# The last stage's narrow matmuls with repeated columns, and a new order of the key folding around them

## What was changed

The `variances` matmul takes all 128 columns of ones where it took one, and VectorE reads the first column of each group. `fold_keys` repeats its 32 columns four times, in four banks where it had two, and `copy_m` takes the first 32 of each 128 columns in two copies. `scatter` repeats its 32 columns up to three times (`COPIES`), and each next matmul overwrites what the repeats of the one before wrote beyond its own columns. The order on TensorE changes too: the last two variances go ahead of the first and second `fold_keys`, and all four matmul pairs of `gel(1)` go behind both first similarities. ScalarE's order follows. On VectorE the two copies of M move behind other steps of the same chain.

```diff
--- before.py
+++ after.py
@@ -342,10 +342,6 @@
 
         PO = [B7[:, 0:D], S1[:, 0, 0:D]]
 
-        def m_bank(n):
-
-            return [PT0, PT1][n // 2]
-
         def fold_bank(n):
 
             return [PT0, PT1, B6, B7][n][:]
@@ -899,11 +895,9 @@
                                          ABANK(j).rearrange("p (n t c) -> p c t n", t=2, c=2 * EHI),
                                          ACT.Copy).then_inc(s["a_evac"], 1)
             gelus(0)
-            gelus(1, 0, 1)
             sim_evac(0, 0)
-            gelus(1, 1, 3)
             sim_evac(0, 1)
-            gelus(1, 3)
+            gelus(1)
             efs(0)
 
             def pair(i, more):
@@ -1210,15 +1204,15 @@
 
                 pe.wait_ge(s["prod_ready"], n + 1)
                 for g in range(4):
-                    mm = nc.tensor.matmul(fold_bank(n)[:, g:g + 1], prod[:, n, P * g:P * g + P], ones[:, 0:1], start=True, stop=True)
+                    mm = nc.tensor.matmul(fold_bank(n)[:, P * g:P * g + P], prod[:, n, P * g:P * g + P], ones[:], start=True, stop=True)
                 mm.then_inc(s["var_done"], 1)
 
             def fold_keys(n):
 
                 pe.wait_ge(s["keys_ready"], n + 1)
-                pe.wait_ge(s["vps_ready"], 1 + n // 2)
                 for g in range(4 * n, 4 * n + 4):
-                    mm = nc.tensor.matmul(m_bank(n)[:, NKEYS * (g % 8):NKEYS * (g % 8) + NKEYS], wqT[:, g, :], keysS[:, g, :], start=True, stop=True)
+                    mm = nc.tensor.matmul(fold_bank(n)[:, P * (g % 4):P * (g % 4) + P], wqT[:, g, :],
+                                          keysS[:, g, None, :].to_broadcast([KD, P // NKEYS, NKEYS]), start=True, stop=True)
                 mm.then_inc(s["m_done"], 1)
 
             def sims_bias(i, xy):
@@ -1260,18 +1254,15 @@
             project(3)
             variances(1)
             gel(0, 6, EHI)
+            variances(2)
             fold_keys(0)
-            variances(2)
-            gel(1, 0, 2)
+            variances(3)
             fold_keys(1)
-            variances(3)
             sims(0, 0)
-            gel(1, 2, 4)
             fold_keys(2)
-            gel(1, 4, 6)
             fold_keys(3)
-            gel(1, 6, EHI)
             sims(0, 1)
+            gel(1)
 
             def codes_t(i):
 
@@ -1290,8 +1281,10 @@
                     else:
                         later(pe, s["a_evac"], i * 8 + j - 1)
                     for n in range(16):
-                        mm = nc.tensor.matmul(ABANK(j)[:, 32 * n:32 * n + 32], U[j // 4][:, :, 16 * (j % 4) + n],
-                                              RS[:, :, :, :, 16 * j + n].rearrange("p t a v -> p (t a v)"), start=True, stop=True)
+                        copies = min(COPIES, 16 - n)
+                        mm = nc.tensor.matmul(ABANK(j)[:, 32 * n:32 * n + 32 * copies], U[j // 4][:, :, 16 * (j % 4) + n],
+                                              RS[:, :, :, :, 16 * j + n].rearrange("p t a v -> p (t a v)")[:, None, :]
+                                              .to_broadcast([P, copies, 32]), start=True, stop=True)
                     mm.then_inc(s["a_done"], 1)
 
             def combine(i):
@@ -1820,7 +1813,7 @@
 
                 part = slice(4 * n, 4 * n + 4)
                 dve.wait_ge(s["var_done"], n + 1)
-                nc.vector.tensor_scalar(vps[:, part], fold_bank(n)[:, 0:4], 0.0, BN_EPS, ALU.max, ALU.add).then_inc(s["vps_ready"], 1)
+                nc.vector.tensor_scalar(vps[:, part], fold_bank(n).rearrange("p (g c) -> p g c", g=4)[:, :, 0], 0.0, BN_EPS, ALU.max, ALU.add).then_inc(s["vps_ready"], 1)
 
             def scaled_keys(n):
 
@@ -1832,9 +1825,11 @@
 
             def copy_m(half):
 
-                dve.wait_ge(s["m_done"], 2 * half + 2)
-                width = XYW
-                nc.vector.tensor_copy(M[:, width * half:width * half + width], m_bank(2 * half)[:, 0:width]).then_inc(s["m_copied"], 1)
+                for n in range(2 * half, 2 * half + 2):
+                    dve.wait_ge(s["m_done"], n + 1)
+                    cp = nc.vector.tensor_copy(M[:, XYW // 2 * n:XYW // 2 * n + XYW // 2].rearrange("p (g k) -> p g k", g=4),
+                                               fold_bank(n).rearrange("p (g c) -> p g c", g=4)[:, :, 0:NKEYS])
+                cp.then_inc(s["m_copied"], 1)
 
             products(0)
             products(1)
@@ -1845,9 +1840,9 @@
             scaled_keys(0)
             query_vars(2)
             scaled_keys(1)
-            copy_m(0)
             query_vars(3)
             scaled_keys(2)
+            copy_m(0)
             scaled_keys(3)
             assert links.value == FOLD_END, links.value
 
@@ -1868,10 +1863,11 @@
                         last = nc.vector.max(t8[:, xy, g, :], scores)
                     tops = links.mark(last)
                     if xy == 0:
+                        links.wait(tops, apart=True)
+                        key_indices(0, slice(0, TH // 2))
                         if i == 0:
                             copy_m(1)
-                        links.wait(tops, apart=True)
-                        key_indices(0, slice(0, TH))
+                        key_indices(0, slice(TH // 2, TH))
                 links.wait(tops, apart=True)
                 for c0, c1, a0, a1, b1 in ((0, 2 * TOPK, 0, 2, TOPK), (2 * TOPK, CAND, 2, TOPK, 2)):
                     last = nc.vector.tensor_tensor(sums[:, :, c0:c1].rearrange("p g (a b) -> p g a b", b=b1),
@@ -2058,6 +2054,7 @@
 
 XYW = PKH * NKEYS
 SUMS_AT, SUMS_MARK = 4, 3
+COPIES = 3
 
 
 def sim_count(i, xy):
```

## The program it belongs to

```python
q = einsum('bnd,de->bne', x, w_q)                      # 16 groups of 128 columns
q = (q - mean(q)) * rsqrt(var(q) + BN_EPS) * bn_gamma + bn_beta
q = q.reshape(b, n, 2, H, KD).transpose(2, 0, 1, 3, 4)
sim = einsum('pbnhd,hkpd->pbnhk', q, keys)              # 2 halves x 8 heads x 32 keys
sx, ix = top_k(sim[0], 8)
sy, iy = top_k(sim[1], 8)
...                                                     # best 8 of the 64 sums, indices, softmax of the scores
h = gelu_new(einsum('bnd,bnhkd->bnhk', x, down_embed[indices]))
h = softmax(scores) * h
out = einsum('bnhk,bnhkd->bnd', h, up_embed[indices])
x = x + tanh(g_ffn[1]) * out
```

## Baseline

| what | value |
|---|---|
| median of 3 runs | 747.68 us |
| the profiled execution's own time | 747.24 us |
| its span, slowest core (core 1) | 745.4 us |
| spans of the other cores | 724.4 to 740.2 us |
| PE busy over the span | 630.5 us (85%) |
| DVE busy over the span | 554.0 us (74%) |
| ACT, POOL busy over the span | 433.9 us, 414.1 us |
| mean granted TensorE clock, core 1 | 0.917 |
| chain of waits: PE, DVE, issue | 67%, 16%, 9% |

### Profiler output for the unedited kernel

One profiled execution on the slowest core, in us unless ns is written; L12 is line 12 of the kernel. 1 busy time (PEld: TensorE's weight loads), 2 busy tenths in 40 slices (PEclk: granted clock), 3 DMA queues, 4 the chain that ended last, 5 costly groups with the idle time before them and its releaser, 6 DMA issues.

```text
span 745.4 us, 20620 instructions; the slowest of 8 cores (724.4 to 745.4 us)
## 1 busy us (share of the span) xinstructions
PE 630.5 (85%) x6352; PEld 555.6 (75%) x6352; DVE 554.0 (74%) x2056; ACT 433.9 (58%) x1126; POOL 414.1 (56%) x666
## 2 busy tenths in 40 slices
PE   4999999999996319999999489999999999882457
PEld 3788878778774319999999468888888888662456
DVE  2788888888885535666666378889888888469995
ACT  2888777777773104444444167878787888332331
POOL 5343666666667455555454366778877773310614
PEclk9999999999998559999999789999999999995565
DMA  4213133120000012223225112222111110000000
GB/s 89 54 41 89 45 80 76 46 64 17 22 18 10 8 28 62 72 73 69 69 67 64 43 51 58 78 71 76 47 30 32 29 33 5 1 0 1 0 1 15
DMA packets 38429, 32.31 MB, mean 43 GB/s; under 512 B 9024, under 2 KB 32323, under 8 KB 38323
## 3 DMA queue, kind: packets, MB, share of 16 engines
q1 hardware_dynamic: 30960, 21.33, 10.7%
q0 software_dynamic: 6368, 8.89, 5.7%
q10 hardware_dynamic: 995, 0.77, 0.4%
HBM read 23.79 MB, written 7.18 MB: 42 GB/s over the span
## 4 chain that ended last, share of the span: by engine, by line
PE 67%; DVE 16%; issue 9%; ACT 3%; POOL 2%; another core or an unknown queue 1%; DMA 1%; SPq 1%; DVEq 0%; ACTq 0%; POOLq 0%
PE S L972 14%; PE S L1159 9%; PE B L1170 9%; PE B L1011 7%; PE PT L989 6%; PE B L1027 3%; PE B L1005 2%; PE B L952 2%; PE B L962 2%; PE PT L986 2%; PE B L1019 2%; DVE E L1418 2%; DVE i L1862 1%; PE B L953 1%; DVE U L1975 1%
## 5 line engine op out<-in xcount | busy, mean ns | idle before, releaser
L972 PE MATMUL S<-Kbd,G 128*128 128x308 f32 x512 | 163.4, 443 | 2.2 <-ACT G L748 1.9
L748 ACT ACTIVATE G<-B,bq 32x128 f32<-32x128 f32 x256 | 92.0, 359 | 61.9 <-PE B L962 54.0
L621 POOL DMA_INDIRECT Xg<-x_rows,order x71 | 72.2, 1018 | 67.5 <-PE PT L1148 57.5
L1418 DVE TENSOR_TENSOR E<-S,mx 128x512 f32<-128x512 f32 (+1 forms) x256 | 108.6, 466 | 0.2
L972 PEld LDWEIGHTS S<-Kbd,G 128*128 128x128 f32 x512 | 89.2, 194 | 23.6 <-issue 4.7
L1407 DVE TENSOR_REDUCE mx<-S 128x8 f32<-128x616 f32 x128 | 100.1, 782 | 6.7 <-PE S L972 5.9
L778 ACT ACTIVATE PTs<-PT 128x512 f32<-128x512 f32 (+1 forms) x192 | 94.3, 522 | 15.2 <-PE PT L989 6.0
L756 ACT ACTIVATE E<-E 128x616 f32<-128x616 f32 x128 | 91.8, 717 | 6.5 <-DVE E L1418 2.6
L1011 PE MATMUL B<-Vbd,PTs 128*64 128x18 f32 x2048 | 81.5, 211 | 4.0 <-issue 2.9
L1011 PEld LDWEIGHTS B<-Vbd,PTs 128*64 128x64 f32 x2048 | 72.5, 139 | 13.2 <-issue 5.4
L989 PE MATMUL PT<-ident,E 128*128 128x128 f32 x512 | 78.5, 275 | 3.5 <-issue 2.3
(11 more groups left out here) (237 smaller groups left out, 1284.9 us busy)
## 6 DMA issues: line engine op xcount, KB each, us to landing
y_rows<-ysb SPq DMA_DIRECT2D x71, 64.0 KB
w<-in_w SPq DMA_DIRECT2D x16, 256.0 KB
ctxT<-in_ctxT SPq DMA_DIRECT2D x64, 58.0 KB
X<-in_x SPq DMA_DIRECT2D x8, 256.0 KB, 4.0
x_rows<-shared SPq DMA_DIRECT2D x32, 64.0 KB
Xg<-x_rows,order POOLq DMA_INDIRECT x71
id_rows<-ids,row_u POOLq DMA_INDIRECT x64
YG<-y_rows,slot_i POOLq DMA_INDIRECT x64
```

Source lines behind the costliest of these rows:

```text
L621: nc.gpsimd.indirect_dma_start(out=Xg[b % NX][:], out_offset=None, in_=x_rows, in_offset=bass.IndirectOffsetOnAxis(ap=order[:, b:b + 1], a ...
L748: cp = nc.scalar.activation(QZ[tile.par][rows, q, :], B6[rows, 0:P], ACT.Identity, bias=bq[l][rows, 0:1])
L972: mm = nc.tensor.matmul(SB[b][:, q % 2, 0:QH * LK], QZ[tile.par][:, q, :], Kbd[tile.par][:].rearrange("p h k -> p (h k)"), start=True, sto ...
L1418: sub = nc.vector.tensor_tensor(e, sc[:, :, :, k0:k1], mq[:, :, :, None].to_broadcast([P, 2, QH, k1 - k0]), ALU.subtract)
```

## On the chip

The kernel now needs 1.9% more time.

The changed kernel takes 762.5 us (median of 4 runs) against 746.6 us for the kernel before; the ratio is 1.0189 with a 95% interval of 1.0124 to 1.0254. The profiled execution took 764.05 us, its slowest core (core 3) spans 762.2 us, and the mean granted clock of that core is 0.906. PE's busy time went from 630.5 to 660.8 us.

A forecast was written before the change was run, and what follows sets the result against it. The prediction took TensorE to bound the last stage during the fold, then VectorE almost to the end, with TensorE's scatter and combine last. Fold +0.8 and combine -1.7 gave -0.9 us on 747.7: 746.8 us, range 743.5 to 750.5.

The forecast's parts named there:

- neither a higher clock nor the repeats should change the scatter's pace: Scatter: 14 matmuls a microsecond at clock 1.00 and 0.50, so a higher clock or repeats should change its pace little.
- VectorE bounds the stage behind the fold: Last stage: after TensorE's fold, up to 662 us, VectorE carries the chain almost to the end, picking keys and one-hots.
- With three times the columns the clock stays at 2.4 GHz in the scatter: Scatter: the clock fell from 1.00 to 0.50 under narrow matmuls; with three times the columns it should stay at 2.4 GHz.
- A combine at full clock gives 1.7 us back: Combine: starting at full clock, its first part falls from 3.75 to 2.36 us or less, its second a little: -1.7 us.
- The fold costs 0.8 us: Fold: the second picks come 0.8 us later, entering the sum as +0.8 us.
- 0.3 us on each widened group of matmuls: Fold: four variance matmuls of 128 columns cost between 0.87 and 1.18 us, about +0.3 us per group.
- the first similarities 0.9 us later: Fold: six widened groups, +1.8 us, less one gel pair, -0.97 us, put first similarities and VectorE's first picks 0.9 us later.
- the second copy of M delay the picks behind it by 0.8 us: Fold: the second copy waits behind half the index searches; 2.0 us on to evacuated second similarities; second picks 0.8 us later.
- The slower case: Scatter: repeats fail to hold the clock, cost +1.6 us; with fold +0.8 and picks another 1 us late, 751 us; slower 0.12.

## Review

### Why the prediction was wrong

The main cause of the loss is the scatter's repeats. Its 32 moving columns are read from places 256 bytes apart, each further column costs some 1.6 ns at either clock, and with up to three copies a bank of 16 matmuls takes 3.06 us where it took 1.54 us. With one copy put back and all the rest of the change kept, the kernel took 744.0 us against 747.7 for the kernel before (ratio 0.9957, 0.991 to 1.0004); with the three copies as the only change it took 758.1 us against 743.0 (ratio 1.0198). With three copies kept but 32 neighbouring columns read in place of the right ones (so with other weights as the result), a bank took 1.46 us; no run changed the distance and kept the values.

Point by point:

- **The step that failed: neither a higher clock nor the repeats should change the scatter's pace.** The prediction read 14 matmuls a microsecond at both clocks from the windows and put the repeats at nothing. (The 14 count those that run in a window; some 10 start, one every 96 ns.) That the pace is the same at both clocks shows that TensorE's own clock does not set it, and not that a matmul has room for more columns. What sets it, at this stride, is the reading of the columns, and that goes with their number: 1.54, 2.31 and 3.06 us a bank for up to one, two and three copies. Where the columns lie in SBUF does not come up in the prediction. The Trainium skill's page "SBUF — State Buffer", section "Door 1: The DMA port swizzle", says that SBUF has lines of 16 bytes and that every access which crosses to a new line pays a penalty, so that 2-byte elements can be strided for free only within 8 of them. Here each column of 2 bytes lies on a line of its own. The trace agrees in direction: 191 ns a matmul with scattered columns against 91 ns with adjacent ones.
- **VectorE bounds the stage behind the fold: true before, no longer after.** On the slowest core of the kernel before only five of the last eight banks are on the chain of waits. At 3.06 us a bank all eight are, and on the mean of the cores the part from the second codes to the end goes from 27.8 to 38.6 us, 10.8 of the 11.7 us by which the stage grew. The first scatter, hidden behind the second choice before, now delays it: 33.7 to 36.3 us.
- **With three times the columns the clock stays at 2.4 GHz in the scatter: it did not.** It fell at 734.0 us, 6 us into a scatter of 25 us whose matmuls came half as often as before. With adjacent columns, three copies and 91 ns a matmul it stayed at full through the last scatter on all eight cores, while with one adjacent copy, and the same values read, it fell on all eight. So the idea held in the run in which the columns were cheap to read.
- **A combine at full clock gives 1.7 us back: that clock was not there.** The prediction took the second part of the kernel before, 2.36 us, for one at full clock, but the clock rose only within it, at 741.8 us. A part wholly at 2.4 GHz takes 1.80 us, the second of the changed kernel. Its first part still takes 3.75 us at 1.2 GHz, so the two take 5.55 us against 3.75 + 2.36 = 6.11 us. In the run with three adjacent copies the clock was full when the combine began and fell 1.2 us later, behind a pause of TensorE, and the two parts took 2.67 + 2.78 = 5.45 us.
- **The fold costs 0.8 us: mis-sized.** The prediction put 0.3 us on each widened group of matmuls and had the first similarities 0.9 us later. A group of four variances takes 0.89 us with 128 adjacent columns of ones against 0.87 us with one, a group of four folded keys 0.89 us against 0.81 or 0.82 us, and the first similarities start 12.6 us after the first similarity bias against 12.8. The prediction also had the second copy of M delay the picks behind it by 0.8 us. On the slowest core that copy ends 17.9 us after the bias against 17.8, and the second similarities start at 18.1 us in both kernels. They then take 1.64 us against 1.03, as the clock falls to 1.2 GHz in them; on core 2 of the changed kernel, at full clock, they take 1.10 us. VectorE starts the second picks at 20.4 us against 20.3, since in the kernel before it was busy with index searches until then. From the first bias to the codes the changed kernel takes 34.2 to 34.8 us where the cores of the kernel before at full clock take 34.6 or 34.7.
- **Overlooked: on some cores the fold ran at half clock.** Only the slowest core was looked at, and its fold was at full clock; cores 3 and 5 took 40.7 and 40.9 us for this part. With the wide fold no core of six profiles took over 36.3 us. This makes most of the 2.0 us by which the stage is shorter than before once the scatter is narrow again (36.2 to 34.6 us of it). That width and not the new order does it was not tried by itself.
- **The slower case, repeats that cost 20 ns a matmul on five banks,** had the right place and too small a price: it was 95 ns, on eight banks.

The repeats add 13.7 us to the mean stage and the fold's part takes 2.0 us off, which makes the 11.7 us of the two profiles. The medians differ by 762.5 - 746.6 = 15.9 us. On the slowest cores of the two profiles the stage took 109.6 against 98.8 us, and it began 6.0 us later in the changed kernel (650.7 us against 644.6 at the latest); 10.8 + 6.0 us is the whole difference of their spans, 762.2 - 745.4 us. The two other profiles with three scattered copies do not show the late start (641.0 and 643.6 us at the latest). What came ahead of the stage is the same code, and why that core was late is open.

### What to carry to other kernels

Widening these matmuls from 32 to 96 columns was free with the columns side by side and doubled their time with the columns 256 bytes apart. So before repeating a moving operand, look at the distance of its elements in SBUF, and not only at the width and the clock. A pace that is the same at both levels of TensorE's clock says that this clock is not the limit, and does not say that there is room. The count of a window includes instructions begun before it; a pace is better read from a line of the chain. Read every core's record where the clock can fall: two cores of eight had lost 6 us in a part in which the slowest had lost nothing.

### What the runs showed of the hardware

- A 16-bit moving operand whose columns lie 256 bytes apart cost 1.60 to 1.67 ns for each further column: 1.54, 2.31 and 3.06 us for 16 matmuls with 512, 992 and 1,440 columns, the last two the same at 1.2 and at 2.4 GHz. The stationary operand of the same matmuls has its columns 128 bytes apart, and yet 128 of them are loaded in the 91 ns that a matmul takes when its moving columns are adjacent.
- Matmuls that overwrite the columns that the one before has just written are not slower: 3.05 us a bank with that overlap and 3.05 us without.
- Three adjacent copies of 32 columns take 1.46 us a bank, one takes 1.36 to 1.57 us: at some 90 ns a matmul, 64 further adjacent columns cost nothing that could be seen.
- The clock fell from 2.4 to 1.2 GHz while PE was busy all the time: in the scatter with one adjacent copy (PE busy 2.00 of 2.00 us, clock 1.00, then 0.51) and, on 5 of 16 cores, in the narrow fold. In the last scatter with three adjacent copies it stayed at 1.00 on all eight cores. With the widened fold in its new order no core of 48 took the 40 us of a fold at half clock, though the clock fell to 0.50 in the second similarities of most.
